# Two transformer layers: the projections taken block by block with the values and first score steps between them, two blocks of layer 2 moved into the first mixture

### What is the reference?

```python
def _L0_attn_ref(x, Wq, bq, Wk, bk, Wv, bv, Wo, bo):
    q = jnp.einsum('btc,hcd->bhtd', x, Wq) + bq[None, :, None, :]
    k = jnp.einsum('btc,hcd->bhtd', x, Wk) + bk[None, :, None, :]
    v = jnp.einsum('btc,hcd->bhtd', x, Wv) + bv[None, :, None, :]
    scores = jnp.einsum('bhtd,bhsd->bhts', q, k) * scale
    probs = jax.nn.softmax(scores + causal, axis=-1)
    y = jnp.einsum('bhts,bhsd->bhtd', probs, v)
    return y @ Wo + bo
...
# _L1_attn_ref: the same, with scores + _alibi_bias(S) ahead of the softmax
x = x + _L0_attn_ref(_layernorm(x, axis=-1), ...)
x = x + _L0_ffn_ref(_layernorm(x, axis=-1), ...)
x = x + _L1_attn_ref(_layernorm(x, axis=-1), ...)
x = x + _L1_ffn_ref(_layernorm(x, axis=-1), ...)
```

### What does the change do?

The values of a block are now projected right behind its queries and keys, and two score steps follow each of the six projection items of blocks 2 and 3 (24 steps in place of 12). In layer 2, blocks 0 and 1 are projected inside the mixture of layer 1, behind its blocks 2 and 3. The low parts are cut in another way: the query weights are scaled once, ScalarE writes the top and the middle part, VectorE forms the rest straight from PSUM. Each block's parts of the first head group are read back as soon as they are stored; the stacks hold keys by block, and their rows in DRAM are 4 KB long where they were 1 KB. Slopes and positions come as tables from the host, only for layer 2 (the rows of the stacks in layer 1 go from 108 and 111 to 96 and 99). The values are stored once, as 17 columns for each head (16 and a one) where a staged copy had 32; small inputs come in few transfers.

```diff
...
+R_MAX = (R_PLACE, R_PLACE + N_PLACE)
+KA = R_MAX
+KB = (R_MAX[0] + 3, R_MAX[1] + 3)
...
+PJ_BANKS = (3, 4, 1, 2, 3, 4)
+PJ_ITEMS = len(PJ_BANKS)
...
-STACK_DMAS = 18
-REST_DMAS = 12
+STACK_DMAS = 12
...
-EARLY = len(A_BLOCKS[0])
-assert EARLY <= 12
...
-def early_steps(n):
-    return range(3 * (n - 3), min(3 * (n - 3) + 3, EARLY)) if 3 <= n <= 6 else ()
+A_STARTS = {sum(len(A_BLOCKS[c]) + 1 for c in range(b)): b for b in range(NB)}
...
+def early_steps(b, n):
+    at = PER_ITEM * ((b - 2) * PJ_ITEMS + n)
+    return range(at, at + PER_ITEM) if b >= 2 else ()
 NSTEP = NG * NA
...
-        k_stack = sb("k_stack", [P, 2, G, T], BF16)
-        v_stage = sb("v_stage", [P, 2, NT, G, HD, 2])
+        k_stack = sb("k_stack", [P, 2, NB, G, TB], BF16)
+        v_all = sb("v_all", [P, NT, H, HD + 1])
         work = sb("work", [P, 8192])
-        v_all = work[:, 0:NT * D].rearrange("p (i c) -> p i c", i=NT)
-        probs = work[:, 4096:8192].rearrange("p (s k c) -> p s k c", s=4, k=2)
-        qk_f = work[:, 4096:5120].rearrange("p (s c) -> p s c", s=2)
+        probs = work[:, 0:4096].rearrange("p (s k c) -> p s k c", s=4, k=2)
...
+            load_x(0)
+            load_attn(0, 0)
+            load_attn(0, 1)
+            sp.dma_start(cols[:, :], columns).then_inc(cols_in, 16)
+            load_x(1)
+            load_attn(0, 2)
...
+            load_x(2)
+            load_x(3)
+            for par in range(2):
+                sp.dma_start(k_stack[R_MAX[0]:KB[0], par, :, :, :].rearrange("r b h t -> r (b h t)").bitcast(I32),
+                             ones.broadcast_to([3, G * T // 2])).then_inc(ones_in, 16)
+            load_attn(0, 3)
...
+            def store_parts(l, b, n):
+                which, m = n % 2, n // 2
+                parts = (q_parts, k_parts)[which]
+                sp.wait_ge(pj_parts[l], 4 * b + n + 1)
+                for g in range(2):
+                    sp.dma_start(parts[:, 2 * m + g, b, :, :, :].rearrange("r d h t -> (d h) r t"),
+                                 qk_p[64 * g:64 * g + 64, n, :, :]).then_inc(pj_out[l][n], 16)
+            def load_parts(group, b0, b1, signal):
+                for n in range(6):
+                    at = slice(HD * n, HD * n + HD)
+                    for stack, parts, r in ((q_stack, q_parts, Q_PARTS[n]), (k_stack, k_parts, K_PARTS[n])):
+                        sp.dma_start(stack[at, group % 2, b0:b1, :, :].rearrange("d b h t -> d b (h t)"),
+                                     parts[r, group, b0:b1].rearrange("b d h t -> d b (h t)")).then_inc(signal, 16)
...
+            def load_places(group):
...
                 par = group % 2
...
+                            for slot in range(2):
+                                sp.wait_ge(pj_out[l][slot], 32 * (b + 1))
+                            load_parts(0, b, b + 1, at_first[l][b])
+                    if l == 0 and b == 1:
+                        load_small()
+                for slot in range(2, 4):
+                    sp.wait_ge(pj_out[l][slot], 32 * NB)
+                load_stack(l, 1)
...
-                        if blk == 0:
-                            sp.wait_ge(a_split[l], 1)
-                            load_stack(l, 1)
...
+            def quarter(l):
+                act.wait_ge(wattn_in[l][0], 16)
+                act.activation(w_attn[:, 0, :, :], w_attn[:, 0, :, :], ACT.Copy, scale=0.25).then_inc(w_quarter[l], 1)
+            def top_part(l, b, n):
+                which, m = n % 2, n // 2
+                act.wait_ge(pj_mm[l], PJ_ITEMS * b + n + 1)
+                if b:
+                    act.wait_ge(pj_out[l][n], 32 * b)
+                act.activation(qk_p[:, n, 0, :], psum[:, PJ_BANKS[n], :], ACT.Identity, bias=bcol[:, l, which, m:m + 1]).then_inc(pj_top[l], 1)
+            def middle_part(l, b, n):
+                act.wait_ge(pj_free[l], PJ_ITEMS * b + n + 1)
+                act.activation(qk_p[:, n, 1, :], qk_r[:, n % 2, :], ACT.Copy).then_inc(pj_cut[l], 1)
...
                     if l == 0 and b:
                         ln_block(2, b - 1)
                         ln_evac(2, b - 1)
+                        if b == 1:
+                            quarter(1)
+                        else:
+                            project(1, b - 2)
...
+            def project(l, b, n):
+                bank = PJ_BANKS[n]
+                before = [m for m in range(n) if PJ_BANKS[m] == bank]
+                if n == 0:
+                    pe.wait_ge(ln_xT[2 * l], KD * (b + 1))
+                if before:
+                    pe.wait_ge(pj_free[l], PJ_ITEMS * b + before[-1] + 1)
+                elif b:
+                    pe.wait_ge(pj_free[l], PJ_ITEMS * b - PJ_BANKS[::-1].index(bank))
+                if n < 4:
+                    which, m = n % 2, n // 2
+                    if b == 0 and which == 0:
...
                                          start=(k == 0), stop=(k == KD - 1))
-                    last.then_inc(pj_mm[l], 1)
...
+                        pe.wait_ge(wattn_in[l][2], 16)
                     for q in range(2):
-                        i = 2 * n + q
...
                                              start=(k == 0), stop=(k == KD - 1))
-                    last.then_inc(pj_mm[l], 1)
-                    for step in early_steps(n):
-                        step_mm(l, step)
+                last.then_inc(pj_mm[l], 1)
+                for step in early_steps(b, n):
+                    step_mm(l, step)
...
+                if n in A_STARTS:
+                    pe.wait_ge(at_first[l][A_STARTS[n]], STACK_DMAS * 16)
+                    if n == 0 and l == 0:
+                        pe.wait_ge(ln_xT[0], 2 * KD)
+                        pe.wait_ge(const_pool, CONST_POOL)
...
                 for h in range(G):
-                    last = pe.matmul(psum[32 * h:32 * h + 32, O_BANK, TB - w:TB], v_stage[:, grp % 2, j, h, :, :].rearrange("p d a -> p (d a)"),
+                    last = pe.matmul(psum[32 * h:32 * h + HD + 1, O_BANK, TB - w:TB], v_all[:, j, G * grp + h, :],
                                      probs[:, (2 * k + h // 2) % 4, h % 2, 0:w], start=(j == 0), stop=(j == TPB * (b + 1) - 1),
                                      skip_group_check=True)
...
+                        if b >= 2:
+                            for n in range(PJ_ITEMS):
+                                project(1, b - 2, n)
+                                if n == 0:
+                                    transpose_part(2, b - 1, 1)
...
+                for n in range(PJ_ITEMS):
+                    bank = psum[:, PJ_BANKS[n], :]
+                    if n < 4:
+                        which, m = n % 2, n // 2
+                        count = 4 * b + n
+                        dve.wait_ge(pj_top[l], count + 1)
+                        if count >= 2:
+                            dve.wait_ge(pj_parts[l], count - 1)
+                        V.scalar_tensor_tensor(qk_r[:, n % 2, :], bank, bcol[:, l, which, m:m + 1], qk_p[:, n, 0, :],
+                                               ALU.add, ALU.subtract).then_inc(pj_free[l], 1)
+                    else:
+                        i = TPB * b + 2 * (n - 4)
+                        dve.wait_ge(pj_mm[l], PJ_ITEMS * b + n + 1)
+                        V.tensor_tensor(v_all[:, i:i + 2, :, 0:HD], bank.rearrange("p (i h d) -> p i h d", i=2, h=H),
+                                        brow[:, 2 * l:2 * l + 1, :].rearrange("p a (h d) -> p a h d", h=H).broadcast_to([P, 2, H, HD]),
+                                        ALU.add).then_inc(pj_free[l], 1)
+                    for step in early_steps(b, n):
+                        step_max(l, step)
...
+                    if l == 0 and b >= 2:
+                        project(1, b - 2)
...
+def place_rows():
+    import numpy as np
...
+    slopes = slope_parts().reshape(3, 1, NG, 1, G, 1)
+    slopes = np.broadcast_to(slopes, (3, 2, NG, NB, G, TB)).reshape(6, NG, -1)
+    t = np.arange(T)
+    places = np.stack([t - t % 8, t % 8]).astype(np.float32).reshape(1, 2, 1, NB, 1, TB)
+    places = np.broadcast_to(places, (3, 2, NG, NB, G, TB)).reshape(6, NG, -1)
+    q = np.concatenate([slopes, places], 0)
+    k = np.concatenate([places, -slopes, np.ones((3, NG, G * T), np.float32)], 0)
+    return bf16_bits(q.transpose(1, 0, 2)), bf16_bits(k.transpose(1, 0, 2))
...
```

More of the change, by code:

```diff
@@ L159, in schedule @@
                 kind, what = A_STEPS[n % NA]
-                cols = 0 if n < EARLY else what[2] * what[4] if kind == "max" else P
+                if n < EARLY:
+                    step_end.append(0.0)
+                    if kind == "row":
+                        rows_at.append(0.0)
+                    order.append(("step", n))
+                    continue
+                cols = what[2] * what[4] if kind == "max" else P
                 pe = max(pe, a) + cols * 0.44
@@ L228, in xn_buffer, with tr_bank, two_layers @@
 def xn_buffer(n, b):
[L231 to L241, removed]
+    at = LN_ORDER.index((n, b))
```

(154 more changed lines are left out.)

321 lines of the change are left out of this document (105 added, 216 removed).

### What did one profiled run look like?

One profiled execution on the slowest core, in us unless ns is written; L12 is line 12 of the kernel. 1 busy time (PEld: TensorE's weight loads), 2 busy tenths in 40 slices (PEclk: granted clock), 3 DMA queues, 4 the chain that ended last, 5 costly groups with the idle time before them and its releaser, 6 DMA issues.

```text
span 1507.3 us, 20135 instructions
## 1 busy us (share of the span) xinstructions
PE 1378.8 (91%) x7816; PEld 627.1 (42%) x7816; DVE 1010.9 (67%) x2035; ACT 684.3 (45%) x853; POOL 238.2 (16%) x359
## 2 busy tenths in 40 slices
PE   3858999999999998999985899999999999799998
PEld 1433333333333344656543333333333334365565
DVE  7667988988988824454465798898888872324221
ACT  2403446665665664221250344666566666423211
POOL 5611141122031000000051114102103110100000
PEclk9887999999999998999997799999999999799999
DMA  4595200900800000000069520080170000000000
GB/s 126 163 127 61 68 5 2 100 6 13 89 5 5 8 5 4 28 1 1 0 173 120 57 75 5 2 100 5 18 84 6 6 7 5 4 0 15 15 14 14
DMA packets 54464, 58.10 MB, mean 39 GB/s; under 512 B 13111, under 2 KB 49887, under 8 KB 54321
## 3 DMA queue, kind: packets, MB, share of 16 engines
q1 hardware_dynamic: 49760, 52.22, 21.6%
q0 software_dynamic: 4608, 4.60, 1.5%
HBM read 37.02 MB, written 15.18 MB: 35 GB/s over the span
## 4 chain that ended last, share of the span: by engine, by line
PE 77%; DVE 12%; DMA 5%; ACT 2%; SPq 1%; POOL 1%; issue 1%; DVEq 0%; ACTq 0%; POOLq 0%
PE psum L887 18%; PE psum L855 15%; PE psum L870 15%; PE psum L980 8%; DVE mx L1130 5%; PE psum L958 5%; PE psum L966 5%; DMA q_stack<-area 2%; PE psum L905 2%; PE psum L873 2%; PE psum L858 2%; PE psum L918 1%; DMA k_stack<-k_parts 1%; DVE area L1147 1%; PE psum L793 1%
## 5 line engine op out<-in xcount | busy, mean ns | idle before, releaser
L730 ACT ACTIVATE work<-psum 128x1024 f32<-128x1024 f32 (+3 forms) x640 | 542.4, 894 | 456.5 <-PE psum L870 244.8
L1130 DVE TENSOR_REDUCE mx<-psum 128x1 f32<-128x512 f32 (+3 forms) x1120 | 679.7, 668 | 96.7 <-PE psum L855 61.2
L855 PE MATMUL psum<-k_stack,q_stack 108*128 108x512 bf16 (+3 forms) x1280 | 394.9, 364 | 37.4 <-DMA k_stack<-k_parts 25.2
L870 PE MATMUL psum<-q_stack,k_stack 111*128 111x512 bf16 (+3 forms) x1280 | 350.7, 355 | 8.7 <-DMA q_stack<-area 7.1
L887 PE MATMUL psum<-work,v_stage 128*32 128x512 f32 (+3 forms) x2560 | 300.7, 542 | 6.6 <-DVE area L1147 5.6
L855 PEld LDWEIGHTS psum<-k_stack,q_stack 108*128 108x128 bf16 x1280 | 116.6, 100 | 317.1 <-DVE mx L1130 235.3
L870 PEld LDWEIGHTS psum<-q_stack,k_stack 111*128 111x128 bf16 x1280 | 118.8, 99 | 155.2 <-ACT work L730 60.9
L980 PE MATMUL psum<-w_mix,work 128*128 128x256 f32 x512 | 124.1, 403 | 0.9 <-DVE work L1273 0.9
L1169 DVE TENSOR_TENSOR xs<-psum,xs 128x512 f32<-128x512 f32 x32 | 22.1, 692 | 135.0 <-PE psum L980 86.5
L980 PEld LDWEIGHTS psum<-w_mix,work 128*128 128x128 f32 x512 | 101.6, 202 | 21.6 <-issue 5.7
L858 PE MATMUL psum<-tri,ident_bf 128*128 128x128 bf16 x512 | 103.4, 228 | 0.0
(11 more groups left out here) (122 smaller groups left out, 948.4 us busy)
## 6 DMA issues: line engine op xcount, KB each, us to landing
q_stack<-q_parts SPq DMA_DIRECT2D x36, 256.0 KB
k_stack<-k_parts SPq DMA_DIRECT2D x36, 256.0 KB
q_parts<-work SPq DMA_DIRECT2D x32, 192.0 KB, 2.8
k_parts<-work SPq DMA_DIRECT2D x16, 384.0 KB, 3.3
xT<-area POOLq DMA_DIRECT2D x32, 128.0 KB, 2.5
q_stack<-q_parts SPq DMA_DIRECT2D x12, 192.0 KB, 10.8
k_stack<-k_parts SPq DMA_DIRECT2D x12, 192.0 KB, 11.9
xs<-x SPq DMA_DIRECT2D x4, 512.0 KB, 5.5
```

The costliest lines, as they stand in the source:

```text
L730: act.activation(probs[:, (2 * k + hh) % 4, :, 0:w], psum[:, 2 * hh:2 * hh + 2, 0:w], ACT.Exp).then_inc(at_exp[l], 1)
L855: last = pe.matmul(dst, q_stack[0:KA, par, i // TPB, h0 + h, i % TPB * P:(i % TPB + 1) * P], k_stack[0:KA, par, h0 + h, s0:s0 + w], start= ...
L870: last = pe.matmul(psum[:, h, 0:w], k_stack[0:KB, grp % 2, h, j * P:(j + 1) * P], q_stack[0:KB, grp % 2, b, h, TB - w:TB], start=True, sto ...
L1130: V.tensor_reduce(mx[:, h0:h0 + nh, i, s0 // TB], slot[:, 0:nh * w].rearrange("p (h c) -> p h c", h=nh), AX.X, ALU.max).then_inc(a_max[l], 1)
```

### What were the times without the change?

| | |
|---|---|
| time, median of 3 runs | 1508.52 us (1504.97 to 1508.96) |
| the profiled execution's own time | 1509.22 us |
| its span | 1507.3 us |
| TensorE (matmuls) busy | 1378.8 us, 91% |
| TensorE weight loads busy | 627.1 us, 42% |
| VectorE busy | 1010.9 us, 67% |
| ScalarE busy | 684.3 us, 45% |
| GpSimd busy | 238.2 us, 16% |
| chain that ended last: TensorE, VectorE, DMA | 77%, 12%, 5% |

### Did it help?

Change in run time: -3.0%.

The kernel took 1462.32 us (median of 4 runs, 1459.70 to 1463.85) against 1506.74 us before (4 runs, 1504.19 to 1508.96): a ratio of 0.9704, with a 95% interval of 0.9678 to 0.973. The profiled execution took 1459.7 us, with a span of 1457.8 us.

The account below looks back on a forecast made before the run. The prediction took TensorE to bound the kernel, with idle time and low clock between projections and steady attention: 1508.5 - 47 (there) - 5 (start) + 4 (mixture) = 1460 us, between 1437 and 1484 us.

Parts of the forecast that it names:

- The place of the time: Between projections and steady attention, idle time and low clock of TensorE: 30 us in layer 1, 33 us in layer 2.
- Longer rows and stores a block earlier should let the first steps run between the projections: Both stretches before steady attention, DMA share at its limit at some 110 GB/s; first maxima also ready before the steady part.
- Three quarters of the 63 us back, 47 us: Between projections and steady attention of both layers, 47 us of the 63 us of idle time and low clock return.
- Some 5 us at the start: At the start, some 5 us gained as the first block's inputs come before small transfers and tables; an estimate.
- 4 us of waits in the mixture, for the two blocks projected there: In the mixture, 4 us lost as the two inserted projections wait for banks and for ScalarE and VectorE.
- Narrower values change nothing: In the products with the values, no change in time, as their matmuls stream the same 512 columns.
- The feared loss of overlap between four heads: In the values, strips of 17 columns might end four heads running side by side: about 2595 us for the kernel.

### Why was the prediction right, and where a step of it was wrong?

The forecast was 1460 us, within 1437 to 1484 us; 1462.3 us was measured. The direction and the place were right, but the sum came out through errors that cancel: it was added up from 47 us between projections and steady attention, 5 us at the start and a loss of 4 us in the mixture. The two traces, whose spans are 49.5 us apart, show 34, 13.3 and a loss of 1.0 us, and 3 us elsewhere.

The main cause of the measured gain of 44.4 us is the new order of work ahead of each layer's attention: each block's parts are read back from DRAM while later blocks are still projected, and score steps run in between. With the reads put back behind the last store and one early step per projection item the kernel took 1495.9 us; with the reads by block but still one step it took 1471.3 us; with both as changed 1462.3 us: 33.6 us hang on this order. In the changed kernel the reads by block are worth 24.6 us and the second step per item 7 to 9 us. In the first of these kernels TensorE waited 25.0 and 24.7 us for the stacks, longer than in the kernel before (10.4 and 14.9 us), so they are worth somewhat less against that kernel (34 us of 49.5 by the two traces), and these pieces can't be added up to the 44.4 us. A third piece is the start: with GpSimd's early fills put back the kernel took 1469.1 us, 6.8 us more.

- **The place of the time: right in the main.** Idle time and low clock between projections and steady attention were read as 30 + 33 = 63 us, in 60 us of each layer. All but 3 us of the gain in the traces lies between the first projection and the steady maxima of each layer and in the start; steady attention of layer 1 took 319.2 us before and 319.0 us after. But in the 60 us from 80 us on and the 60 us from 780 us on the changed kernel still has 46 to 47 us of idle time and low clock, so only some 16 of the 34 us came from there, and the rest from just before and just behind.
- **Longer rows and stores a block earlier should let the first steps run between the projections: wrong in the rows, right in the order.** The steps do run there, and TensorE waits for the stacks no more. But with the rows in DRAM cut back to 1 KB and everything else kept the kernel took 1460.2 us. Longer rows do make the reads a little faster: those of 256 KB land after 16.0 and 18.0 us (medians for queries and keys), with 1 KB rows after 17.0 and 19.2 us. But that is worth nothing in the time. What helped is when the reads are issued. (In the kernel before only the queries' rows were 1 KB long throughout; the keys of the later head groups came in rows of 4 KB already.)
- **Three quarters of the 63 us back, 47 us: the term that was mis-sized.** From the first projection to the steady maxima of layer 1 the traces gained 16.2 us, and on the same way in layer 2 17.9 us, 34 us together. The forecast saw one wait there, for the stacks, and that one went. It did not see the row of maxima that the scores also wait for. In the changed kernel block 1's row, three transfers of 4 KB, goes out just behind the reads of the next group's stack, 3 MB, and lands 15.0 us after issue, and TensorE idles 9.8 us in each layer. With these reads held back until the row had landed the row took 1.6 us and the kernel 1442.1 us, 20.3 us less, more than the 13 us that are missing. The sign was in the kernel before: transfers of such rows stand on its chain with 16.05 and 8.11 us in layer 1 and 8.66 us in layer 2. Part of the loss was low clock. TensorE's granted clock was 0.50, the lower of its two levels (1.2 GHz), from about 90 to 111 us; with the reads held back it fell as well, at about 89 us, but was back at about 99 us.
- **Some 5 us at the start: too small, and mostly for another reason.** In the traces the first projection starts at 13.9 us instead of 27.1 us. The forecast thought of the order of transfers. With GpSimd's fills put back the first projection starts at 22.9 us and the kernel takes 6.8 us more: VectorE's four normalising instructions take 8.6 us beside the fills and 1.4 us without. The 4.2 us from 27.1 to 22.9 us are left for the transfers and all else at the start; no run takes them apart.
- **4 us of waits in the mixture, for the two blocks projected there: too large, and the move itself was not needed.** Beyond the 20.7 us of work moved in, the mixture grew by 1.0 us. With all four blocks projected behind the mixture, in the new order, the kernel took 1458.7 us.
- **Narrower values change nothing: right.** Their matmuls were busy 300.7 us before and 297.2 us after. The feared loss of overlap between four heads did not come.

The Trainium skill, page "SBUF — State Buffer", section "SBUF: two separate sides", says that VectorE (in some of its modes and operand forms) and GpSimd share a pair of ports as an exclusive lock, held for a whole instruction, while the other blocks fully. The traces agree: with the fills put back VectorE's 1.4 us of work ended only behind them, after 8.6 us, and in the kernel before one of the four instructions took 7.07 us beside a fill of 6.92 us. They also show that not every instruction is held: three small ones on 128x4 elements ran in their usual 0.16 to 0.18 us while GpSimd filled memory.

The Trainium skill, page "DMA: Bandwidth & Descriptors", section "Queues, rings and completion order", says that each DMA engine goes round its queues packet by packet, by which one would expect a few small transfers on another queue to pass quickly. Here the row went out on GpSimd's queue and the reads on SyncE's, and it still took 15.0 us beside them and 1.6 us without them; the measurement decides. The same page, under "Back-pressure in remote DMA", says of transfers between cores that stalled writes of a DMA engine stall its other queues too. That would fit, as each read writes only 16 partitions, but no run here shows it.

### What carries over to other kernels?

Read data back block by block as soon as it is stored, and let the first consumers run between the producers; for that the moment of issue counted, not the length of the rows. After such a reordering, look at what now falls on the same moment: a bulk prefetch that nobody needs soon can hold up a transfer of a few KB that the bounding engine waits for, and one wait that orders the two was worth 20 us here, where the length of the rows was worth nothing. Such a transfer can stand on the chain of the kernel before already; price it there. Keep large fills on GpSimd out of a start in which VectorE leads.

### What did the runs show of the hardware?

- The last of three transfers of 4 KB landed within 1.6 us alone and after 15.0 us beside 12 reads of 256 KB issued on another queue.
- Those reads, each to 16 partitions, moved 117 GB/s with rows of 4 KB and 104 GB/s with rows of 1 KB (91 to 104 us, DMA engines fully busy in both).
- A number row written by GpSimd to one partition (1x2048) held up a VectorE instruction on 128x4 elements for 3.2 us that otherwise takes 0.17 us.
- The granted clock of TensorE fell to 0.50 near 90 us with the wait of 9.8 us behind it and without; with the wait it stayed there for some 20 us, without it for some 10 us.
